# Interleaving the one-hots of two nodes instead of eight in the fused adjacency stage

## The edit

The constant `RUN` goes from 8 to 2. It is the innermost extent of the counters and of both sets of one-hots, so the values of RUN nodes interleave there: before, the elements that a pair matmul reads for one node lie 8 fp16 values (16 bytes) apart in weights and in moving columns; after, 2 values (4 bytes). `make_hot` writes as many elements as before, as 16 groups of runs of two instead of 4 groups of runs of eight. The counters that POOL fills once shrink from 128 x 8 to 128 x 2 per partition.

```diff
 OH = 32
-RUN = 8
+RUN = 2
 TYPE_BITS = 3
```

## What the kernel has to compute

```python
def _rgcn_conv(h, src, dst, edge_types, W, root, bias):
    seg = dst * R + edge_types
    msg = h[src]
    sums = segment_sum(msg, seg, N_NODES * R).reshape(N_NODES, R, -1)
    cnt = segment_sum(ones, seg, N_NODES * R).reshape(N_NODES, R, 1)
    mean = sums / maximum(cnt, 1.0)
    return einsum('nrd,rde->ne', mean, W) + h @ root + bias

h = maximum(_layernorm(x), 0);  x = x + rgcn(h, ...)   # 3 convolutions, relu between
h = maximum(_layernorm(x), 0);  x = x + L1(h, ...)     # neighbours both ways
h = maximum(_layernorm(x), 0);  x = x + L2(h, ...)     # two mean convolutions
h = maximum(_layernorm(x), 0);  x = x + L3(h, ...)     # sequential sum in a ball
```

## The kernel as it stood

| | |
|---|---|
| time, median of 3 (lowest to highest) | 3654.07 us (3649.85 to 3654.22) |
| the profiled execution: time, span | 3650.38 us, 3648.6 us |
| pair matmuls (line 857) | 1600, first at 120.0 us, last at 1212.9 us |
| PE, DVE, ACT, POOL busy over the span | 60%, 56%, 23%, 28% |
| granted TensorE clock, 300 to 700 us, 700 to 1100 us | 1.00, 0.99 |
| q1 (the stores and loads), over the span | 409.22 MB |

### Its profile

One profiled execution on the slowest core, in us unless ns is written; L12 is line 12 of the kernel. 1 busy time (PEld: TensorE's weight loads), 2 busy tenths in 40 slices (PEclk: granted clock), 3 DMA queues, 4 the chain that ended last, 5 costly groups with the idle time before them and its releaser, 6 DMA issues. The chain is left out here.

```text
span 3648.6 us, 49862 instructions
## 1 busy us (share of the span) xinstructions
PE 2195.0 (60%) x15126; PEld 1203.3 (33%) x15126; DVE 2032.4 (56%) x9315; ACT 850.8 (23%) x1810; POOL 1035.4 (28%) x1090
## 2 busy tenths in 40 slices
PE   2899999999999799989998788810000000000000
PEld 1355555555555455545555444400000000000000
DVE  7555555555555244431112452317888888888896
ACT  1333333433333100000001010101222222222231
POOL 6100000000000000013000000267777777777752
PEclk8799999999999999999999888955555555555555
DMA  3122222222222588859884946732222222222210
GB/s 98 46 109 108 108 108 108 122 116 119 121 115 108 212 292 272 272 189 326 273 276 158 325 118 221 245 88 54 55 55 55 54 55 55 54 54 55 54 40 16
DMA packets 271034, 483.97 MB, mean 133 GB/s; under 512 B 29120, under 2 KB 239934, under 8 KB 264454
## 3 DMA queue, kind: packets, MB, share of 16 engines
q1 hardware_dynamic: 232310, 409.22, 31.9%
q0 software_dynamic: 34624, 70.83, 7.5%
q10 hardware_dynamic: 3920, 2.03, 0.2%
HBM read 354.49 MB, written 127.54 MB: 132 GB/s over the span
## 5 line engine op out<-in xcount | busy, mean ns | idle before, releaser
L1323 PE MATMUL bank<-l_slot,parts 128*128 128x512 f16 (+1 forms) x4550 | 903.0, 357 | 41.8 <-DMA l_slot<-adj 23.1
L1676 POOL DMA_INDIRECT g_ring<-table,g_source x764 | 725.9, 950 | 261.6 <-issue 235.0
L857 PE MATMUL bank<-b_hot_code_b,b_hot_low_b 128*128 128x250 f16 x1600 | 770.7, 621 | 0.0
L1323 PEld LDWEIGHTS bank<-l_slot,parts 128*128 128x128 f16 x4550 | 399.0, 99 | 486.6 <-DMA l_slot<-adj 23.8
L818 ACT ACTIVATE b_batch<-bank 128x1000 f16<-128x1000 f32 (+1 forms) x400 | 395.1, 988 | 683.5 <-PE bank L857 683.5
L871 PEld LDWEIGHTS bank<-b_batch,parts 128*128 128x128 f16 x6250 | 390.3, 100 | 227.3 <-issue 227.0
L1486 POOL CAST place_i<-place 128x25 int32<-128x25 f32 x1 | 0.2, 205 | 1495.2 <-POOLq L84 1495.2
L871 PE MATMUL bank<-b_batch,parts 128*128 128x128 f16 (+1 forms) x6250 | 412.6, 220 | 1.9 <-issue 1.9
L1738 ACT ACTIVATE parts<-g_ring,g_c 128x128 f32<-128x128 f32 x764 | 227.4, 386 | 410.6 <-DVE g_c L1896 410.6
L857 PEld LDWEIGHTS bank<-b_hot_code_b,b_hot_low_b 128*128 128x128 f16 x1600 | 211.1, 146 | 257.5 <-issue 253.0
L1430 DVE SCALAR_TENSOR_TENSOR l_acc<-bank,rcnt,l_acc 128x128 f32<-128x128 f32 x200 | 56.8, 344 | 424.8 <-PE bank L1334 424.8
(11 more groups left out here) (297 smaller groups left out, 2181.1 us busy)
## 6 DMA issues: line engine op xcount, KB each, us to landing
l_slot<-adj SPq DMA_DIRECT2D x60, 1664.0 KB, 7.3
adj<-b_batch SPq DMA_DIRECT2D x49, 2000.0 KB, 8.4
l_slot<-adj SPq DMA_DIRECT2D x60, 1536.0 KB, 6.8
l_slot<-sum_adj SPq DMA_DIRECT2D x18, 1664.0 KB, 9.0
l_slot<-sum_adj SPq DMA_DIRECT2D x18, 1536.0 KB, 9.5
sum_adj<-b_total SPq DMA_DIRECT2D x49, 400.0 KB, 11.1
g_ring<-table,g_source POOLq DMA_INDIRECT x764, 2.5
l_column<-sum_adj SPq DMA_DIRECT2D x6, 1664.0 KB, 12.0
```

Source lines behind the costliest of these rows:

```text
L857: last = pe.matmul(banks[:, at:at + 2 * C], hot_low[:, k, g, :, i], hot_code[:, k, g, :, i], start=True, stop=True)
L1323: one = pe.matmul(bank, now[:, a, part, :], slot[hb % slots][:, 0:n, (a - a0) * NB:(a - a0 + 1) * NB], start=(k == 0 and a == 0 and part = ...
L1676: pool.indirect_dma_start(l.ring[:, k, t, :], None, table, bass.IndirectOffsetOnAxis(l.source[:, k, t:t + 1], 0)) \
```

## Timing with the edit

The kernel now needs 14.2% less time.

The changed kernel takes 3135.51 us (median of 4 runs, 3132.92 to 3136.95) against 3654.14 us before: ratio 0.8582, 95% interval 0.8567 to 0.8597. The profiled execution took 3136.14 us, its span is 3134.3 us.

What follows compares the result with a forecast made beforehand. It took TensorE (22.9 us a pass) and VectorE (23.0 us) as level and, with waits, 26 us a pass: 25 x 17.7 = 442 us off 3654 us, about 3215 us, 8 in 10 between 3160 and 3440 us.

Steps and rivals of the forecast that it cites:

- What bounds the stage: Fused stage, 120 to 1213 us: TensorE is never idle; a unit takes 2.73 us, 1.77 us of it four pair matmuls.
- The price of a close column: Pair matmuls on TensorE: columns 4 bytes apart stream like contiguous ones, 0.47 ns each, about 117 ns instead of 443 ns.
- The rule behind it: SBUF reads of pair matmuls: 16-byte lines need at least two hits each for full speed; 4 bytes apart gives four.
- VectorE's one-hots: One-hot builds on VectorE: same size and unit steps in pairs, so expected to stay near 2.23 us each.
- The way to a slower kernel: One-hots on VectorE at 2.3 ns a run take 4.7 us each, kernel about 3800 us; chance of slower 0.05.
- the allowance for waits: Fused stage: TensorE and VectorE, level at 22.9 and 23.0 us a pass, wait on each other, so 26 us a pass.

## Afterwards

### Why the direction was right and the range too high

**The main cause.** The kernel became 519 us faster because the 250 moving columns of a pair matmul stand 4 bytes apart instead of 16, and TensorE takes them at 115 ns a matmul instead of 443 ns. With the columns alone at 4 bytes the kernel took 3143.3 us; with the weights alone at 4 bytes, 3655.4 us (one run). So it is the columns for all but about 8 us, shown by undoing either half. 1600 matmuls x 328 ns is 525 us, and TensorE was the engine that filled the stage.

**What bounds the stage** was read rightly: TensorE was never idle before, and took 2.73 us for one unit of work, of which 1.77 us for four pair matmuls.

**The price of a close column** was right to a few per cent. The prediction took the pace of the aggregation's mostly contiguous columns as 0.47 ns a column, 16 matmuls in 0.96 us, and so 117 ns a pair matmul. The row that it read counts 17 matmuls, which gives 0.44 ns a column and 110 ns; 115 ns was measured, between the two, so the closeness of 117 ns is in part luck. It priced the matmul by its moving columns without telling them from the weights, and the trace of before could have hinted at that: the weight load's record was 146 ns long within 443 ns.

**The rule behind it** was left as a guess, and the guess was partly wrong. The Trainium skill's "Advanced Engine Details and Errata", section "SBUF Cachelines", asks for two hits or more on each 16-byte line for full speed. By that rule 8 bytes apart would be as fast as 4 bytes. The run with both operands 8 bytes apart took 3299.4 us and 220 ns a pair matmul, so for these columns the measurement goes against it: 115, 220 and 443 ns at 4, 8 and 16 bytes. The prediction's sum did not need the rule, because at 4 bytes the rule and the measured trend both give a fast matmul.

**VectorE's one-hots** stayed at 2231 ns with runs of two, as expected. The way to a slower kernel that the prediction named, one-hots of 4.7 us because a small halving add with runs of two cost as much as one with runs of four, did not come about. Its 2.3 ns a run does not follow from the add that it cites (445 ns for 125 runs of two is 3.6 ns a run).

**The step that failed** is the allowance for waits. The sum had TensorE at 22.9 us a pass and VectorE at 23.0 us, and then raised the pass to 26 us "with two engines level and waiting on each other". The pass took 23.2 us. Without the allowance the larger term gives 3654 - 25 x (43.7 - 23.0) = 3136.5 us, and 3135.5 us was measured. The allowance, 3 us x 25 or about 75 us, was not taken from any row; the forecast of 3215 us came out 80 us too long, and the low end of the range (3160 us) lay over the result. That the sum without it comes within 1 us is in part luck. Sixteen units leave out TensorE's other matmuls (lines 879, 884 and 888), so the pass before was summed to 43.7 us where the trace of before shows 44.1 to 45.4 us inside the stage; the pass after was 23.2 us and not 23.0 us, and the first and the last passes fell by other amounts. One pass of before, from the timeline of VectorE:

```profile
427.17 1.82 DVE L735 TENSOR_TENSOR b_total<-b_batch 128x3200 f16<-128x3200 f16 x1
471.48 1.82 DVE L735 TENSOR_TENSOR b_total<-b_batch 128x3200 f16<-128x3200 f16 x1
```

**Why the pass stayed at 23.2 us.** TensorE and VectorE each need the whole pass, and neither adds waits for the other. In 400 us of the fused stage no wait of VectorE for TensorE is left, nor one of TensorE for VectorE; VectorE is busy for 22.6 us of the 23.2 us, and the rest lies between its own instructions. With about 3.7 us a pass taken off VectorE (63 us in 400 us) the kernel took 3133.6 us, the passes still 23.2 us in the mean, and the 63 us turned into waits: TensorE alone needs that long. With 3.4 us a pass taken off TensorE the kernel took 3126.5 us, and the passes inside the stage still 23.2 us; the 9 us, at the edge of what the intervals resolve, came from the two ends of the stage: VectorE alone needs that long too. With both taken off, the passes took 19.97 and 20.19 us in turn and the kernel 78 us less. Had the handshakes between the two cost 3 us a pass, the passes would have been longer than either engine's own work. That it is the double buffers of one-hots, `batch` and PSUM that keep the two apart is argued from the code; no run took a buffer away.

### What to carry to other kernels

When a matmul's moving columns are strided, read their pace from the starts in the timeline and compare it in ns a column with a matmul whose columns are contiguous; if the strided one fills the stage, bring its columns closer before anything else, and split the change by operand to see which one pays. When the slowest engine is cut down to the level of the next, sum each engine's work per pass, with the gaps between its own dependent instructions, and take the larger sum as the likeliest time; add for waits only what the present trace shows as waits that the change would keep. Once two engines are level, a cut on one alone shows almost nothing, and the test is to cut both. Read such a cut from the pass length in the trace: the time of the whole kernel also holds what the first and the last pass gained.

### What the runs showed of the hardware

For fp16 moving columns at the full granted clock (1.00 in the stretches read), a matmul of 250 columns took 115 ns at a distance of 4 bytes, 220 ns at 8 and 443 ns at 16: nearly twice for each doubling. No run had columns closer than 4 bytes or farther than 16 in this matmul. The aggregation's mostly contiguous columns took 0.44 ns each (17 matmuls of 128 columns in 0.96 us), the columns 4 bytes apart 0.46 ns. The weights' distance cost little: with 16 bytes the load's record is 144 ns long instead of 98 ns, and the matmuls beside it took 118 ns instead of 113 ns in the mean of many units, 3143 instead of 3136 us for the kernel. VectorE compared 4000 fp16 elements in 2231 to 2233 ns with inner runs of eight, four and two.
